# Reordering the loads and splits at the passage between two attention layers

### What does this kernel compute?

```python
# layer 0, N = 1024 pixels per image
h = group_norm(x)                                   # 32 groups
q, k, v = split(einsum('oc,bcn->bon', qkv_w, h) + qkv_b)
attn = softmax(einsum('bhcn,bhcm->bhnm', q / 8, k))
out = einsum('oc,bcn->bon', proj_w, einsum('bhnm,bhcm->bhcn', attn, v)) + proj_b
x = x + out
# layer 1
q = einsum('dc,bcn->bnd', Wq, x) + bq               # d = 64
k = einsum('dc,bcn->bdn', Wk, x) + bk[:, None]
v = einsum('dc,bcn->bdn', Wv, x) + bv[:, None]
res = einsum('bcj,bij->bci', v, softmax(einsum('bnd,bdm->bnm', q, k)))
out = res * gamma + x
```

### Which lines change?

In the last image of layer 0, SyncE issues the loads of the query and key weights and of the first two input tiles before it waits for GpSimd's sums and loads the residual, instead of after it. The load of the value weights goes from there to behind the last head's move and the third and fourth input tile. On VectorE the splits of the value weights go from before the eight `project_out` to behind them.

```diff
@@ layer 0, SyncE
             sp.wait_ge(pv_ready, b * HEADS + HEADS)
+            if last:
+                prepare(sp, 0)
             sp.wait_ge(acc_done, b * HEADS * ADDS + HEADS * ADDS)
             sp.dma_start(res.rearrange("p j n -> p (j n)").rearrange("p (k n) -> p k n", k=KC), x_tiles(b)).then_inc(xr_in, 16)
-            if last:
-                prepare(sp, 0)
             move_out(b, HEADS - 1, b * HEADS + HEADS)
@@ layer 0, VectorE
             if last:
-                prepare(dve)
+                prepare(dve, 0)
             else:
...
             for j in range(4, PJ_ITEMS):
                 project_out(b, j)
+            if last:
+                prepare(dve, 1)
@@ prepare_sync
             for k in range(2):
                 load_x(sp, 0, k)
-            sp.dma_start(raw_v[:], w_v.rearrange("(k p) o -> p k o", p=P)).then_inc(wv_in, 16)
         else:
             for k in range(2, KC):
                 sp.wait_ge(x_lo_done, k - 1)
                 load_x(sp, 0, k)
+            sp.dma_start(raw_v[:], w_v.rearrange("(k p) o -> p k o", p=P)).then_inc(wv_in, 16)
@@ prepare_vector
-    def prepare_vector(dve):
+    def prepare_vector(dve, part):
+        if part == 1:
+            for k in range(KC):
+                dve.wait_ge(w_hi_done, 2 + k)
+                nc.vector.tensor_tensor(wv[1][:, k, :], raw_v[:, k, :], wv[0][:, k, :].bitcast(F32),
+                                        ALU.subtract).then_inc(setup_done, 1)
+            return
         dve.wait_ge(w_hi_done, 1)
         nc.vector.tensor_tensor(wqk[1][:], raw_qk[:], wqk[0][:].bitcast(F32), ALU.subtract).then_inc(setup_done, 1)
         for k in range(KC):
             split_lo(dve, 0, k)
-        for k in range(KC):
-            dve.wait_ge(w_hi_done, 2 + k)
-            nc.vector.tensor_tensor(wv[1][:, k, :], raw_v[:, k, :], wv[0][:, k, :].bitcast(F32),
-                                    ALU.subtract).then_inc(setup_done, 1)
```

### Where does the old version spend its time?

One profiled execution on the slowest core, in us unless ns is written; L12 is line 12 of the kernel. 1 busy time (PEld: TensorE's weight loads), 2 busy tenths in 40 slices (PEclk: granted clock), 3 DMA queues, 4 the chain that ended last, 5 costly groups with the idle time before them and its releaser, 6 DMA issues.

```text
span 2664.2 us, 39014 instructions
## 1 busy us (share of the span) xinstructions
PE 2604.4 (98%) x13824; PEld 1819.8 (68%) x13824; DVE 1785.3 (67%) x2531; ACT 941.6 (35%) x1158; POOL 1071.5 (40%) x453
## 2 busy tenths in 40 slices
PE   6999999999999999999999999999989999999998
PEld 5665765765586567557665765765578888888887
DVE  5688479658847874885688479658665565556555
ACT  2343144235314432451343144234332343234322
POOL 0496079329806940991496079229800000000000
PEclk9999999999999999999999999999999999999999
DMA  3662554265345525443662554264343222322232
GB/s 131 186 151 76 170 138 112 88 200 137 87 146 164 127 93 182 118 96 113 185 151 78 172 139 107 87 205 100 88 143 107 67 78 67 106 75 79 72 93 79
DMA packets 149210, 319.19 MB, mean 120 GB/s; under 512 B 22992, under 2 KB 23632, under 8 KB 149072
## 3 DMA queue, kind: packets, MB, share of 16 engines
q1 hardware_dynamic: 146512, 317.09, 41.8%
q10 hardware_dynamic: 2560, 0.26, 0.1%
HBM read 176.50 MB, written 100.66 MB: 104 GB/s over the span
## 4 chain that ended last, share of the span: by engine, by line
PE 88%; issue 5%; DMA 3%; ACT 1%; DVE 1%; POOL 1%; SPq 1%; POOLq 0%; DVEq 0%
PE ps L633 15%; PE ps L674 15%; PE ps L605 13%; PE ps L1123 13%; PE ps L695 7%; PE ps L624 7%; PE ps L683 6%; PE ps L1074 4%; PE ps L1083 2%; PE ps L663 2%; PE ps L1095 2%; PE ps L1065 2%; DMA l_k_ll<-l_k_ll 1%; ACT pt L323 1%; POOL acc L294 1%
## 5 line engine op out<-in xcount | busy, mean ns | idle before, releaser
L294 POOL TENSOR_TENSOR acc<-acc,pt 128x1024 f32<-128x1024 f32 x384 | 913.3, 2378 | 30.1
L481 DVE TENSOR_REDUCE half_max<-ps 128x1 f32<-128x512 f32 x1024 | 657.1, 687 | 148.9 <-PE ps L624 148.5
L323 ACT ACTIVATE pt<-ps 128x1024 f32<-128x1024 f32 x512 | 523.6, 1027 | 360.8 <-PE ps L633 359.6
L294 POOL TENSOR_TENSOR acc<-pt 128x1024 f32<-128x1024 f32 x64 | 153.5, 2398 | 808.3 <-ACT pt L323 808.3
L624 PE MATMUL ps<-k_hi_rows,q_hi_rows 64*128 64x512 f32 x1024 | 445.2, 466 | 7.2 <-DVE half_max L481 6.5
L674 PE MATMUL ps<-pt,v_sb 128*64 128x512 f32 x2048 | 451.1, 593 | 0.0
L674 PEld LDWEIGHTS ps<-pt,v_sb 128*64 128x64 f32 x2048 | 145.7, 137 | 289.0 <-issue 267.9
L605 PE MATMUL ps<-ho,wqkv_hi 128*128 128x512 f32 x1024 | 323.2, 397 | 0.0
L633 PE MATMUL ps<-q_hi_rows,k_hi_rows 64*128 64x512 f32 x1024 | 311.5, 438 | 5.1 <-ACT pt L323 5.1
L624 PEld LDWEIGHTS ps<-k_hi_rows,q_hi_rows 64*128 64x128 f32 x1024 | 175.8, 183 | 169.3 <-DVE half_max L481 62.9
L633 PE MATMUL ps<-q_lo_rows,k_hi_rows 64*128 64x512 f32 x1024 | 268.0, 392 | 0.0
(11 more groups left out here) (108 smaller groups left out, 3727.6 us busy)
## 6 DMA issues: line engine op xcount, KB each, us to landing
k_hi_rows<-k_hi_scratch SPq DMA_DIRECT2D x128, 256.0 KB, 4.8
k_lo_rows<-k_lo_scratch SPq DMA_DIRECT2D x128, 256.0 KB, 4.4
ho<-o_stage SPq DMA_DIRECT2D x128, 256.0 KB, 3.7
x_sb<-x_scratch SPq DMA_DIRECT2D x36, 512.0 KB, 5.0
x_res<-x_scratch SPq DMA_DIRECT2D x66, 256.0 KB, 3.0
xb<-x SPq DMA_DIRECT2D x32, 512.0 KB, 5.7
q_hi_scratch<-pt SPq DMA_DIRECT2D x64, 256.0 KB, 2.6
q_lo_scratch<-pt SPq DMA_DIRECT2D x64, 256.0 KB, 3.2
```

What stands on the lines that cost most here:

```text
L294: nc.gpsimd.tensor_tensor(sums, pt[:, 0, :] if j == 1 else sums, pt[:, j, :], ALU.add).then_inc(acc_done, 1)
L323: nc.scalar.activation(pt[:, t, :], ps[:, bank:bank + 2, :].rearrange("p a n -> p (a n)"), ACT.Exp).then_inc(exp_done, 1)
L481: nc.vector.tensor_reduce(half_max[:, c * QT // 2 + t, half:half + 1], ps[:, c, :], AX_X, ALU.max, negate=True).then_inc(max_done, 1)
```

### How fast was the old version?

| what | value |
|---|---|
| time, median of 3 runs | 2667.38 us (2664.7 to 2669.26) |
| profiled execution, its own time | 2666.0 us |
| its span | 2664.2 us |
| PE busy | 2604.4 us, 98% of the span |
| DVE busy | 1785.3 us, 67% |
| ACT busy | 941.6 us, 35% |
| POOL busy | 1071.5 us, 40% |
| chain that ended last | PE 88%, issue 5%, DMA 3%, ACT 1%, DVE 1%, POOL 1%, SPq 1% |
| load of an input tile of layer 1 (x_sb), 36 of them | 512 KB, median 5.0 us from issue to landing |

### What happened to the run time?

The kernel needs nearly the same time, 0.33% less.

The changed kernel takes 2657.15 us (median of 6 runs, 2655.32 to 2659.6) against 2666.1 us for the kernel before beside it (6 runs, 2664.27 to 2669.26): ratio 0.9967, 95% interval [0.9954, 0.9979], 9 us or 0.33% faster. The span of the profiled execution went from 2664.2 to 2655.3 us.

What follows compares the result with a forecast made beforehand. Tensor work fills 98% of the span, so PE bounds the kernel; layer 1 starting at 1947.8 instead of 1956.33 gives 8.5 us, everything behind shifts with it, 8.5 to 9 us in all: 2658.6 us, range 2655.5 to 2662.5.

Steps and rivals of the forecast that it cites:

- The wait of 5.44 us for the move: Before the last projection's fourth quarter: the last head's move lands near 1939, so PE's 5.44 us idle vanish.
- The last quarter of the projection and the additions: Last projection: quarter takes 5.5 instead of 7.15 us, ending near 1946.5; VectorE's residual additions run from 1945.1 to 1947.8.
- no loss at the moved splits: Layer 1's start: the value weights' splits (2.49 us) end near 1953, just as PE has done queries and keys.
- up to 1 us of gain if the clock stayed up: Layer 1's start: PE's clock may stay up over the short gap, for up to 1 us of gain.
- The way to no clear gain: Last head's move still queues behind residual and two tiles, keeps most of its 12 us: 2664.5 us; same 0.12.
- the 2.78 us: After the last projection: PE idle 2.78 us until VectorE has added four residual tiles, begun only after the value weights' splits.

### Why was the prediction right?

The prediction was 2658.6 us, within 2655.5 to 2662.5, some 8.5 to 9 us faster; measured were 2657.15 against 2666.1 us, ratio 0.9967 [0.9954, 0.9979].

**The main cause.** Layer 1's start hangs on VectorE's residual additions of the last image, and the change starts them 8.48 us sooner, counted from the first matmul of the last projection (21.80 instead of 30.28 us). Eight kernels were traced: the kernel before, the change, and the six that make only one or two of its three parts. In all eight the first matmul of layer 1 came 2.95 or 2.96 us after the first addition, whatever PE had waited for in between. Two parts of the change bring that forward almost alone, 7.18 of the 8.48 us: the first input tiles' loads ahead of the residual, and the value weights' splits behind the additions. All times in us, counted from the first matmul of the last projection (the second column is a duration):

| kernel | PE's wait for the last head's move | PE done with the last projection | first addition | first matmul of layer 1 | first matmul of the second image |
|---|---|---|---|---|---|
| before | 5.44 | 30.45 | 30.28 | 33.23 | 121.14 |
| only the value weights' load moved behind | 1.49 | 25.11 | 29.11 | 32.06 | 120.60 |
| only their splits moved behind the additions | 5.76 | 30.67 | 28.12 | 31.07 | 117.45 |
| only the tiles' loads moved ahead | 1.35 | 24.94 | 26.23 | 29.18 | 117.12 |
| change, splits back | 0 | 23.29 | 25.72 | 28.67 | 117.01 |
| change, tiles' loads back | 0.66 | 24.25 | 24.28 | 27.24 | 116.32 |
| change, value weights' load back | 0.62 | 24.22 | 23.10 | 26.05 | 112.49 |
| the change | 0 | 23.30 | 21.80 | 24.75 | 111.70 |

Up to the second image, the splits alone gave 3.69 us, the tiles alone 4.02, both together 8.65, and the value weights' load the last 0.79, to 9.44. Moved alone, that load gave 0.54 us and no difference in the time (ratio 0.9998 [0.9988, 1.0007]).

**The wait of 5.44 us for the move.** The prediction named it first and had it vanish because the 1 MB of value weights leaves the queue ahead of the move. It vanished, but in the kernel before it was not what the start hung on. With the load alone moved behind, the wait fell to 1.5 us, and PE's wait for the additions grew from 2.78 to 6.9 us, since the weights now landed at 1948.57 and their splits still stood ahead of the additions. With the splits alone moved, the wait stayed at 5.76 us, and the kernel gained. The chain of waits of the kernel before said so: it goes through the input tiles and VectorE, and the move is not in it.

The wait still had to go. Layer 1 starts when the later of two paths ends, the additions on VectorE or the last projection on PE, and the second, which holds the wait, ended only 2.78 us before the first (30.45 against 33.23). With the splits alone moved, layer 1 started 0.40 us after PE was done, so with that wait left no more than 0.40 us was to be had there. Counted on PE, the 8.48 us are 5.44 of this wait, 1.71 of the last quarter of the projection, which no longer restarts at half the clock, and 1.33 of the wait for the additions; but that says where the time was spent, and not which part of the change brings it. The prediction came out right since it followed both paths to their ends (PE near 1946.5, VectorE near 1947.8) and took its 8.5 us from the later one, VectorE's (last tile's split at 1945.1, four additions of 0.67 us), not from PE's idle time.

**Why the move was late.** In the kernel before, the residual, the query and key weights, two tiles and the value weights, 4.25 MB, were issued from 1926.20 on, and the move behind them at 1934.07; PE got it at 1946.40. Either remedy alone is nearly enough: 1 MB taken out (1.49 us of waiting left), or 1.25 MB of it started 3.4 to 3.9 us sooner in the passage, where the prediction said some 3 (1.35 us left); with both the wait is 0. Kernels with the same order of transfers differ by up to 0.8 us in this wait. The Trainium skill, DMA: Bandwidth & Descriptors, section Queues, rings and completion order, says that on each DMA engine the descriptors of one ring are consumed in ring order. The traces agree with that as far as they go: a transfer of 256 KB of a head's output takes 3.7 us in the median of six, and the two of this move took 8.4 and 11.6 us in the kernel before and 3.2 and 3.7 us in the changed one. That the order in the rings, and not the bytes in flight, made the difference is not shown.

**The last quarter of the projection and the additions.** Predicted were an end near 1946.5, additions from 1945.1, and layer 1 some 8.5 us sooner than at 1956.33. Measured were PE's end at 1945.55 (1947.00 less 1.45), additions from 1944.05, and a start 8.48 us sooner in the passage; the whole execution stood 0.85 us earlier already at the projection. The move was expected to land near 1939 and landed near 1937. The tile loads were estimated at 5 to 6 us and took 5.43 in the chain.

**What came behind the start.** The prediction counted no loss at the moved splits and up to 1 us of gain if the clock stayed up. The splits ended at 1951.81, 0.76 us before PE's first value product. From the first matmul of layer 1 to the second image it gained 9.44 - 8.48 = 0.96 us. The queries and keys took 5.57 instead of 7.13 us, 1.56 less, and 0.6 us of that went again in the first image, with PE waiting 0.29 us for the stacked keys; where the rest went was not followed. The granted clock of these stretches (span in us, PE busy, and further on PEclk as a share of 2.4 GHz), before and after the change:

```profile
1956.33:1959.50 3.17, 3.17 (x8) 2.49 (x9) 2.40 (x4) 0.00 (x0) 0.00 (x0) 0.50 1.03 383
```

```profile
1947.00:1950.00 3.00, 3.00 (x13) 2.51 (x14) 3.00 (x6) 0.00 (x0) 0.00 (x0) 1.00 1.02 386
```

Eight matmuls in 3.17 us at 1.2 GHz before, thirteen in 3.00 us at 2.4 GHz after.

**The way to no clear gain** was that the move stays late and only the 2.78 us go, for 2.9 us in all. The run with the splits alone is nearly that case: the wait for the move stayed at 5.76 us, the 2.78 us fell to 0.40, and 3.69 us were gained up to the second image, 2.16 of them at layer 1's start and the rest as the queries and keys then ran at the full clock. What should have brought it about did not happen: behind the residual and the two early tiles the move came in time, and with the 1 MB of value weights ahead of it too it was only 0.62 us late (1.35 us with the splits in their old place).

**What stays open.** That the time came out so near the forecast is in part luck. The traced span is 8.9 us shorter: 9.44 us up to the second image and 0.85 in layer 0 before the passage, less 1.39 in the stretch behind the start of the second image. That stretch, with the same instructions in all kernels, took 617.0 to 624.0 us in the eight traces; whether it depends on the change was not separated.

The times carry less than the traces, of which there is one for each kernel: with the splits put back the trace gains 4.13 us up to the second image, and the time's ratio is 0.9997 [0.9987, 1.0006]; with the tiles put back 4.82 us and 0.9993 [0.9984, 1.0003]. Both lie just outside what the interval allows (3.5 and 4.3 us). By the times alone a gain is shown for the whole change, for the change with the value weights' load put back (0.9976 [0.9965, 0.9986]) and, narrowly, for the tiles alone and the splits alone; the ranking of the parts rests on the traces. Some traces are of unusual executions: with the tiles put back it was the fastest of ten (2656.93 us, median 2661.87), with the load alone moved the slowest of ten (2666.87, median 2664.24). The whole change was timed beside other runs of the kernel before (2666.1 us) than the six kernels (2663.84 and 2665.29 us).

That the tile loads and the move would end sooner with the value weights' load earlier still, ahead of the residual, was not tried: it goes into memory of `pt`, which is still being read then.

### What carries over to other kernels?

An engine's longest idle time is not what a stage is worth: look for it in the chain that ended last. Here 5.44 us of TensorE waiting could be cut to 1.5 with no difference in the time, while 2.49 us of splits moved behind the additions, out of that chain, gave 3.7 us up to the second image, part of it by keeping the clock up. Then look at the path that ends next: here it was the projection with that same wait, which ended 2.78 us earlier, and a change that shortens only VectorE's path stops there. At a passage between two stages, find the one instruction that the next stage always follows (the first addition, 2.95 us ahead of it in eight traces), and move everything that it does not need behind it and the loads that it does need ahead of the big transfer.

### What did the runs show of the hardware that was not expected?

The clock after a short idle time did not go by its length alone. After 2.78 us of idle time in the kernel before, TensorE restarted at 0.50 of full speed; after 2.99 us in the kernel with the tiles put back it went on at 1.00:

```profile
1949.00:1952.00 3.00, 3.00 (x13) 2.50 (x14) 3.00 (x6) 0.00 (x0) 0.00 (x0) 1.00 1.05 403
```

In the kernel before there had been another 5.44 us of idle time, at 1941 to 1946.40; in the other kernel only 0.7 us. Whether that is the reason was not tested. The 24 matmuls of the queries and keys took 7.13 to 7.76 us behind idle times of 2.78, 4.24, 5.38 and 6.95 us, and 5.56 to 5.58 us behind 0.40, 1.45, 1.83 and 2.99 us. Nor did the clock always fall within the pause: behind the 4.24 us (the tiles' loads alone moved) the first matmul still took 0.49 us, as at the full clock, and the third to the ninth 0.63 us.

A load's time to land told where it stood in the queue more than its size: the same 1 MB took 15.5 and 15.7 us between the tiles and the move, 12.9 and 13.4 with the tiles started early, and 5.7 to 8.1 us behind all of them.

From the second image on, where nothing was changed, TensorE's waits for the copies of the split keys came to 4.6 to 9.9 us in the eight traces; the difference of 5.3 us is more than half of what the change was worth, and a reason to read such a change in the passage itself.
